# A decoder layer in one kernel: in the last turns of its pipeline, the attended products moved ahead of the silu rows' transposes, and the rounding moved ahead of the tile's join

### Which function is being tuned?

```python
# x: (8, 112, 512) = 896 rows, 7 tiles of 128 rows; F = 1408
x = _layernorm(x + _L0_attn_ref(x, ...))
...
# cross-attention, per batch: attn = softmax over a window of 9 keys
out = jnp.einsum('bhqk,bkhd->bqhd', attn, v).reshape(b, lq, H * HD)
x = _layernorm(x + out @ W_o)
...
# FFN
qx, sx, sc = _reorder_quantize_x(xf, up_reorder_index)   # row max, fp8
g = _qlinear(qx, sx, sc, w_gate, ...)
u = _qlinear(qx, sx, sc, w_up, ...)
t = jax.nn.silu(g) * u
qt, st, sct = _reorder_quantize_x(t, down_reorder_index) # row max, fp8
y = _qlinear(qt, st, sct, w_down, ...)
x = _layernorm(x + y)
```

### What was edited?

In the last turn (b = 7) TensorE runs the attended products before the transposes of the silu rows of tile 4, and ScalarE drains them in that order; the ring's order follows. ScalarE's drains of the last turn's transposed probabilities move from the head of turn 7 into turn 6, ahead of the deviation of tile 5. On VectorE, in turn 6, the rounding of tile 4's silu rows runs before the add of tile 5's join instead of behind it; turn 7 had that order already.

```diff
@@ parts
-                return (("PT", "AA"), ("KT", "AAA" * keys), ("HT", "AA" * down), ("PV", "AAAA"), ("DN", "D" * down),
+                turned, attended = ("HT", "AA" * down), ("PV", "AAAA")
+                first, second = (attended, turned) if b == LAST else (turned, attended)
+                return (("PT", "AA"), ("KT", "AAA" * keys), first, second, ("DN", "D" * down),
@@ TensorE, the turns
                         if b + 1 < B:
                             turn_keys(b, b + 1)
+                        if b == LAST:
+                            attend(b)
                         if b > 2:
                             pe.wait_ge(hq_set, b - 2)
                             for k, (first, end) in enumerate(HT_CHUNKS):
                                 turn_hidden(b, k, first, end)
-                        attend(b)
+                        if b < LAST:
+                            attend(b)
@@ ScalarE, the turns
                 for b in range(B):
-                    store_probs(b)
+                    if b < LAST:
+                        store_probs(b)
+                    else:
+                        store_outputs(b)
                     if b + 1 < B:
                         store_keys(b)
...
                     if b > 1:
                         scale_x(b - 2)
-                    store_outputs(b)
+                    if b < LAST:
+                        store_outputs(b)
...
                     if b + 2 < B:
                         store_queries(b, "QN", (0,))
+                    if b == LAST - 1:
+                        store_probs(LAST)
                     if b > 0:
                         deviation(b - 1)
@@ VectorE, the turns
-                    if b == LAST:
+                    if b >= LAST - 1:
                         round_hidden(b - 2)
                     if b > 0:
                         add_y(b)
                         variances(True, b > 2)
                     if b + 2 < B:
                         rotary_queries(b, "QR")
-                    if 1 < b < LAST:
+                    if 1 < b < LAST - 1:
                         round_hidden(b - 2)
```

### What did one profiled run look like?

How to read it: one execution, slowest core, us unless ns; L and a number is a source line. 1 busy time by engine, 2 the same in 40 slices (tenths; PEclk the granted TensorE clock), 3 DMA queues, 4 the chain that set the end, 5 groups by cost and what they waited for, 6 DMA issues and landing times.

```text
span 663.0 us, 11702 instructions
## 1 busy us (share of the span) xinstructions
PE 604.0 (91%) x4559; PEld 444.0 (67%) x4571; DVE 502.2 (76%) x806; ACT 325.5 (49%) x768; POOL 212.2 (32%) x191
## 2 busy tenths in 40 slices
PE   5999999999999996899969999999999999969753
PEld 5699967876787653488868694875867848635321
DVE  0997899889989888476672848869779688775674
ACT  1677765576556576423433063642733527334433
POOL 3143442442063006710434345146234450020110
PEclk9999999999999999899998999999999999998976
DMA  8999491362254634300105010010100200000000
GB/s 281 409 237 197 120 204 49 99 152 55 70 114 114 200 115 125 96 1 16 45 16 143 7 38 12 1 49 0 42 25 0 65 0 19 1 0 17 0 16 32
DMA packets 40272, 52.74 MB, mean 80 GB/s; under 512 B 25995, under 2 KB 30738, under 8 KB 38682
## 3 DMA queue, kind: packets, MB, share of 16 engines
q1 hardware_dynamic: 32729, 34.71, 17.7%
q0 software_dynamic: 7488, 17.29, 11.1%
HBM read 43.46 MB, written 4.16 MB: 72 GB/s over the span
## 4 chain that ended last, share of the span: by engine, by line
PE 68%; DVE 18%; ACT 7%; issue 3%; DMA 1%; POOL 1%; DVEq 0%; SPq 0%; ACTq 0%
PE ring L1249 12%; PE proj_ps L688 9%; PE ring L1176 6%; PE ring L1270 5%; PE s_ps L1215 4%; PE ring L1182 3%; PE proj_ps L697 3%; PE ring L1163 3%; PE ring L1238 3%; PE proj_ps L733 3%; PE ring L1290 2%; ACT prob L858 2%; PE s_ps L1210 2%; DVE prob L924 2%; PE score_ps L709 2%
## 5 line engine op out<-in xcount | busy, mean ns | idle before, releaser
L688 PE MATMUL proj_ps<-x_t,w_in 128*128 128x224 f32 x512 | 107.4, 364 | 6.8 <-DMA w_in<-in_w_qk 6.7
L259 POOL DMA_INDIRECT rows_kv<-key_table,row_idx x64 | 63.1, 986 | 133.5 <-PE ring L1238 114.2
L688 PEld LDWEIGHTS proj_ps<-x_t,w_in 128*128 128x128 f32 x512 | 95.9, 193 | 10.6 <-issue 6.7
L1249 PE MATMUL ring<-w_in,oc_t 128*128 128x512 f32 x224 | 97.3, 592 | 0.0
L858 ACT ACTIVATE prob<-score_ps,smax 112x112 f32<-112x112 f32 x256 | 66.1, 367 | 53.4 <-DVE smax L914 53.4
L1249 PEld LDWEIGHTS ring<-w_in,oc_t 128*128 128x128 f32 x224 | 42.3, 190 | 50.6 <-issue 50.2
L1111 POOL TENSOR_TENSOR w_in<-w_in,up 128x1024 f32<-128x1024 f32 (+1 forms) x12 | 24.7, 2080 | 94.0 <-ACT w_in L1438 94.0
L914 DVE TENSOR_REDUCE smax<-score_ps 112x8 f32<-112x896 f32 x32 | 34.8, 1087 | 11.3 <-PE score_ps L709 10.8
L1372 ACT ACTIVATE q_n<-ring 128x448 f32<-128x448 f32 x32 | 17.0, 576 | 47.9 <-PE ring L1182 47.9
L1562 DVE SCALAR_TENSOR_TENSOR xprob<-outside,s_ps 112x512 f32<-112x512 bf16 x16 | 10.3, 684 | 39.9 <-PE s_ps L1215 39.9
L921 DVE TENSOR_REDUCE ssum<-prob 112x8 f32<-112x896 f32 x32 | 34.3, 1072 | 8.2 <-ACT prob L858 8.2
(11 more groups left out here) (182 smaller groups left out, 1287.1 us busy)
## 6 DMA issues: line engine op xcount, KB each, us to landing
rows_kv<-in_ctx_t SPq DMA_DIRECT2D x8, 750.0 KB, 5.4
w_in<-in_w_o SPq DMA_DIRECT2D x4, 1024.0 KB, 5.4
w_in<-in_w_qk SPq DMA_DIRECT2D x3, 1024.0 KB, 14.8
raw<-in_w_down POOLq DMA_DIRECT2D x4, 704.0 KB, 8.1
key_table<-key_rows POOLq DMA_DIRECT2D x8, 281.2 KB, 7.7
x_t<-in_x_t SPq DMA_DIRECT2D x4, 448.0 KB, 5.1
x_all<-in_x SPq DMA_DIRECT2D x1, 1792.0 KB, 9.9
out<-x_all SPq DMA_DIRECT2D x7, 256.0 KB, 2.0
```

What stands on the lines that cost most here:

```text
L259: pool.indirect_dma_start(rows_kv[half][:, t, :], None, table[:], bass.IndirectOffsetOnAxis(row_idx[:, b * NT + t:b * NT + t + 1], 0))\
L688: mm = pe.matmul(r[:, i * 2 * T:(i + 1) * 2 * T], wqk[:, j, 2 * e + i, c, :], x_t[pair % 2][:, c, :], start=(c == 0), stop=(c == DC - 1))
L1249: mm = pe.matmul(r[:, :], oc_t[:, h, at:at + P], wvo[:, h, :], start=(h == 0), stop=(h == NH - 1))
```

### How fast was the old version?

| | |
|---|---|
| median of 3 runs | 663.75 us (663.09 to 664.16) |
| profiled execution | 664.8 us, its span 663.0 us |
| busy over the span | PE 91%, DVE 76%, ACT 49%, POOL 32% |
| join of tile 5 (turn 6) on PE, from and to | 574.80, 588.55 |
| transposes of the last probabilities on PE, from and to | 588.37, 589.30 |
| silu rows' transposes, PV, down product of turn 7 on PE: starts | 595.07, 596.35, 600.45 |
| reciprocal of the deviation for tile 5 on DVE; end of its rounding | 594.93; 600.46 |
| first gate product of turn 7 on PE; its scaling on DVE | 604.16; 605.64 |
| granted clock of PE, 588 to 594; 595 to 601; 602 to 628 | 1.00; 0.50; 1.00 |
| gate or up product of 512 columns, x4 matmuls, clock 1.00; 0.50 | 1.03 us, one every 0.86; 1.89 us, one every 1.70 |

### Faster or slower?

The edit hardly moved the run time (-0.49%).

The kernel after takes 661.12 us (median; 659.87 to 661.76) against 664.37 us for the kernel before beside it (663.09 to 664.69): a ratio of 0.9951, interval 0.9936 to 0.9965, or 3.25 us less. The profiled execution took 659.89 us, its span is 658.1 us (before 663.0).

The account below looks back on a forecast made before the run. The prediction took ScalarE's drains and scaling, then VectorE's rounding (to 601.6), as the limit; the down product's add (2.35) gives 603.95 against 605.64, so 663.75 - 1.7 = 662.1 us, range 660.4 to 664.0.

Parts of the forecast that it names:

- Where the rounding can start and what it does to the add: VectorE, turn 6: rounding starts 0.3 us before the join ends, takes 4.2 us; add starts at 592.5 instead of 588.57.
- The half of the attended products that waits: TensorE: half of PV runs at once; its fourth bank waits for the join's add (about 593.3); PV ends near 595.2.
- The limit of the stretch: VectorE: tile's rounding ends at 601.6, the down product's add (2.35) follows, giving 603.95 against 605.64, 1.7 us gained.
- The down product: TensorE, before turn 7's gate products: done by 600.6, ahead of the tile's rounding, which ends at 601.6.
- Behind it the order is old and the gain is kept: All work after the changed stretch: the 1.7 us gain carries through to the end, 663.75 - 1.7 = 662.1.
- the clock: TensorE, six gate and up products: low level may make their last result some 4 us later, time near 665.5; slower 0.15.

### Why the prediction had the direction and half of the size

**The main cause.** Two parts are seen in the traces, 3.0 us together, against 3.25 us between the medians. One is the changed stretch: from the end of ScalarE's scaling in turn 6 to the first gate scaling of turn 7 it took 17.26 to 17.36 us in four profiles of the kernel before (two of them with extra matmuls in its tail) and 15.77 to 16.00 us in four with the new order, some 1.5 us less. In the old order all 32 attended products ran between the silu rows' transposes and the down product, 3.76 us at 1.2 GHz; in the new one half of them, and with the new order alone all of them, run while TensorE waits for the rounded silu rows, none stands in front of the down product any more, and it ends 13.5 us after ScalarE's scaling instead of 15.0 us. The other part is TensorE's granted clock where the change touches nothing: the last gate and up products of turn 8 ran at 1.2 GHz (0.50) in both profiles of the kernel before and at 2.4 GHz in that of the kernel after, and their six scalings took 6.31 against 4.82 us, 1.49 us. With 66 extra matmuls that feed nothing in TensorE's idle time behind the last join, both kernels had these scalings in 4.82 us, the kernel before became 2.7 us faster by itself, and the two medians came to 660.77 and 659.32 us, 1.45 us apart (0.6 to 2.6 by the spread of the executions).

**Where the rounding can start and what it does to the add: right.** The prediction said that the rounding, put ahead of the join's add, can begin only 0.3 us before the join ends, as ScalarE's scaling ends then, and pushes the add back by 4 us. In the profile it began 0.04 us after the scaling, and the add began 4.17 us after it instead of 0.29 us.

**The half of the attended products that waits: right.** The prediction let half of them run at once and the rest stop at the fourth bank, which the join's add drains. TensorE's second group of 16 waited 2.49 us for that drain:

```profile
591.85 1.27 PE L1240 MATMUL ring<-prob_t,rows_kv 64*128 64x112 f32 x16 [2.49 <-DVEq L1636]
```

**The limit of the stretch: wrong, with a total that came out.** The prediction had VectorE's rounding of the tile as the last to end, one microsecond behind the down product. Measured against the end of ScalarE's scaling, that rounding ended after 12.7 us (13.3 forecast), and the down product after 13.5 us (12.3 forecast). The down product was the mis-sized term: at 1.2 GHz it took some 4.4 us, from its first weights at 595.9 to 600.3, and ended 3.9 us behind ScalarE's last drain of the silu rows, where the prediction had 2.3 us. That it ended 1.1 us late and the rounding 0.6 us early left the limit within 0.2 us of the forecast one: 1.7 us forecast for the stretch, 1.54 us measured, which was luck. The line that shows it is VectorE's down scaling, which had waited 0.76 us for TensorE:

```profile
600.30 0.75 DVE L1643 SCALAR_TENSOR_TENSOR mask<-ring,hs,down_s 128x512 f32<-128x512 f32 x1 [0.76 <-PE ring L1292]
```

In the kernel before, ten matmuls of that down product took 2.80 us, as the clock rose over them from 0.50 to 1.00; in the kernel after ten took 3.91 us. The duration of a product is a price only together with the clock that was granted in its row.

**"Behind it the order is old and the gain is kept": the step that failed.** The order behind was the old one, but its durations were not. From the first gate scaling of turn 7 to that of turn 8 nothing moved (29.71 and 29.62 us); then the six scalings behind the last gate products shrank by 1.49 us and the rest by 0.34 us. The prediction had named the clock, but as a price and in turn 7: the low stretch might fall onto that turn's gate and up products, bring their last result some 4 us later and the time to 665.5 us. It fell onto the down product in front of them and was over when they began. In turn 8, where nobody had looked, it moved off the gate products. The profile of before had the number ready: gate products starting every 1.69 us in turn 8 and every 0.86 us in turn 7 are the same work at two clocks, so 1.5 us was at stake there.

**Which part of the change does it.** The new order on TensorE and ScalarE, without the early rounding, took 15.77 us in the stretch and 0.9954 of the time before: all of the effect. The early rounding alone took 16.82 us, a gain of 0.54 us in the stretch, as the attended products then waited 1.95 us for ScalarE, whose drains of the probabilities stood behind a deviation 4 us late. The prediction followed the early rounding step by step and did not ask what the order would do without it. With the rounding left behind the add, TensorE waited 3.39 us for the rounded silu rows, yet ScalarE could drain them 0.5 us sooner than with the whole change, as the attended products were drained by then. The lower clock took this back: ten matmuls of the down product ran 4.38 instead of 3.91 us. So the early rounding showed no gain here; whether it costs 0.5 us at an equal clock is not shown.

**What stays open.** The two profiles of before differ from that of after also in the first stage: the same eight matmuls of the output product took 5.40 and 5.20 us against 3.70 us. That isn't tied to the change, as the new order alone had 5.31 us and the kernel before with 66 extra matmuls 5.26 us, while four other kernels, two of either order, had 3.70 us. It can shift an execution by up to 1.7 us, and the measured 3.25 us (2.3 to 4.3 by the interval) may carry some of it; how much is not shown. Whether the old order always puts the lower clock on the last gate products isn't settled: both profiles of it did, but a third of its 49 later executions took 662.2 us or less (none of the six beside the kernel after), which two long parts hardly allow, and no profile of such an execution was taken. With the early rounding alone these products were at the full clock, in the same order of turns. So some 1.5 us is the worth of the order, and the other 1.5 us hangs on where idle time falls.

On this the Trainium skill, page "TensorE: Matmul & The Clock Gate", section "Part 1: The HAM clock gate", says that the gate follows its own time and doesn't start anew with the kernel, so that one kernel's count of slow matmuls varies from run to run. By that rule equal work can differ in time wherever TensorE has just been idle, and the traces agree: the same eight matmuls of an unchanged stage took 3.70 us in some profiles and 5.20 to 5.40 us in others, two profiles of the unchanged kernel before among them (5.40 and 5.20 us).

### What carries over to other kernels?

When two engines wait for each other at a turn's end, first look for work that needs neither and put it into the gap in each engine's list and in the order of the buffers; here that alone gave the whole 1.5 us, and the earlier rounding, which delayed an add that freed a bank, gave nothing more. Price a product behind an idle stretch at both clocks, and list all products that ran at the lower clock in the whole tail: any shift of time can move the low stretch onto them or off them. A gain below half a per cent is to be read as marks in the trace, stretch by stretch, since the clock alone moved unchanged parts by 1.5 us.

### What did the runs show of the hardware?

TensorE's granted clock has two levels in these rows, 0.50 and 1.00, and products of 512 columns started every 0.42 us (1.69 for four) at the lower and every 0.22 us (0.87 for four) at the higher. The Trainium skill's page "TensorE: Matmul & The Clock Gate", section "Wait — 56ns, not 53.3ns?", gives 426.7 and 215.7 ns for 512 columns, and the trace agrees.

Extra work made the kernel faster: 66 matmuls that feed nothing took the kernel before from 663.47 to 660.77 us. The last down product took 2.54 us in the profile of the kernel after with them and 3.46 us in that of the kernel before, with the same matmuls around it.
